# Preparing the weights inside the first sublayer instead of ahead of it

### What does this kernel compute?

```python
x = L0_attn_a_u                       # (16, 2048, 1024) fp32
x = x + attn_a(layernorm(x))          # W_in, 3-tap conv, gate, 4-tap conv, gate, W_out
x = x + ffn(layernorm(x))             # W1 (4096x1024), gelu, W2 (1024x4096)
x = x + attn_b(layernorm(x))          # W_qkv, causal softmax attention
x = x + ffn(layernorm(x))             # the same W1 and W2

def bitlinear(x, W, b):               # both matmuls of ffn
    w_scale = clip(mean(abs(W)), EPS)              # one number for the tensor
    Wq = clip(round(W / w_scale), -1, 1) * w_scale # -1, 0 or 1 times the scale
    x_scale = clip(max(abs(x), axis=-1), EPS)
    xq = clip(round(x * (127 / x_scale)), -128, 127) * (x_scale / 127)
    return einsum('bnd,hd->bnh', xq, Wq) + b
```

### What was edited?

The block of preparation ahead of the sublayers is gone. W_in is still cast first, now with the stores on the GpSimd queue behind each load. All else is cut into slices that are emitted within attn_a of sequence 0: 2 slices after each of the 16 normalized tiles, 2 ahead of each group of 4 column chunks in a window, 3 ahead of each output tile, and the rest behind the last output tile. A slice is one scan chunk, one W_qkv tile, or one 128x1024 piece of ternary W1 or W2, with its own load, transposes and store. W2 is now built in 32 pieces. `winb` takes one column chunk per load (`WG = 1`, 256 KB) instead of four (1024 KB), in both sequences. The ffn that follows waits for all the stores.

```diff
...
+    WC = [None, None]
+
+    def emit_prep_lite(wqload):
         for part in range(3):
             for i in range(DC):
                 par = i % 2
                 wq_s = wqload[:, par * D:(par + 1) * D]
-                dep = [wc_prev[par]] if wc_prev[par] else []
+                dep = [WC[par]] if WC[par] else []
                 ldc = dma("gpsimd", wq_s, W_in[i * 128:(i + 1) * 128, part * D:(part + 1) * D], deps=dep)
...
+                stc = dma("gpsimd", win_s[i * 128:(i + 1) * 128, part * D:(part + 1) * D], wq_s, deps=[ldc])
+                WC[par] = stc
+
+    prep_done = [l_bin, l_sw, l_sb, l_iw, l_ib, l_bqk, l_bo, l_bv, l_id, l_ca,
+                 o_ones_b, o_ones_f, o_half]
+    PH = {"stq": None, "bw1": None, "bw2": None, "ws1i": None, "ws2i": None}
+    st1_list = []
+    st2_list = []
...
+        def mk_scan(src, par, st, acc, scol_c):
+            def go():
+                gd = [SCG[par]] if SCG[par] else []
+                ld = dma("sync", wscan[:, par * 1024:(par + 1) * 1024], src, deps=gd)
+                rs = P.op("vector", (lambda e: e.reduce_sum(scol[:, scol_c:scol_c + 1],
+                          wscan[:, par * 1024:(par + 1) * 1024], AX, apply_absolute_value=True)),
+                          deps=[ld, st["prev"]], fence=True)
+                SCG[par] = rs
+                st["prev"] = P.op("vector", (lambda e: e.tensor_add(acc[:], acc[:], scol[:, scol_c:scol_c + 1])),
+                                  deps=[rs], fence=True)
+            return go
...
+        s1_sl = [mk_scan_init(st_s1, accv)] + [mk_scan(W1v[:, a:a + 1, :], a % 2, st_s1, accv, 0)
+                                               for a in range(H // 128)]
+        s2_sl = [mk_scan_init(st_s2, accv2)] + [mk_scan(W2v[:, a:a + 1, d0 * 1024:(d0 + 1) * 1024],
+                                                        (a * 4 + d0) % 2, st_s2, accv2, 1)
+                                                for a in range(D // 128) for d0 in range(4)]
...
+        QG = {0: None, 1: None}
+
+        def mk_wq(i):
+            def go():
+                wq_s = wqload2[:, 0:D]
+                dep = [QG[0]] if QG[0] else []
+                ld = dma("gpsimd", wq_s, W_qkv[i * 128:(i + 1) * 128, :], deps=dep)
+                qs = qstage[:, 0:DC * 128]
+                ev = transpose_blocks(
+                    lambda bb, wq_s=wq_s: wq_s[:, bb * 128:(bb + 1) * 128], DC,
+                    (lambda e, j, hi, ps, qs=qs: e.copy(qs[:, j * 128:hi * 128], ps[:, 0:(hi - j) * 128])),
+                    [ld] + dep, batch=True)
+                stq = dma("gpsimd", wqkvT_s.rearrange("(dc p) e -> p dc e", p=128)[:, :, i * 128:(i + 1) * 128], qs, deps=[ev])
+                QG[0] = stq
+                PH.setdefault("stqs", []).append(stq)
+            return go
+
+        TG = {0: None, 1: None}
+        SG = {0: None, 1: None}
+        TP = [None]
+
+        def mk_tern(W_ap, wskey, i, qc, store_ap, out_list):
+            def go():
+                wtern, ternb, tB2, tstage = (bufs["wtern"], bufs["ternb"],
+                                             bufs["tB2"], bufs["tstage"])
+                par = (i * 4 + qc) % 2 if W_ap is W2 else i % 2
+                w_s = wtern[:, par * 1024:(par + 1) * 1024]
+                t_s = ternb[:, par * 1024:(par + 1) * 1024]
+                wsi = ws1i_pp if wskey == "ws1i" else ws2i_pp
+                gd = [TG[par]] if TG[par] else []
+                ld = dma("gpsimd", w_s, W_ap[i * 128:(i + 1) * 128, qc * 1024:(qc + 1) * 1024], deps=gd)
+                a = P.op("vector", (lambda e: e.tensor_scalar(t_s, w_s, wsi[:, 0:1], 0.5, OP.mult, OP.is_gt)),
+                         deps=[ld, PH[wskey], TP[0]])
+                b = P.op("vector", (lambda e: e.tensor_scalar(tB2[:, 0:1024], w_s, wsi[:, 0:1], -0.5, OP.mult, OP.is_lt)),
+                         deps=[ld, PH[wskey], TP[0]])
+                t = P.op("vector", (lambda e: e.tensor_sub(t_s, t_s, tB2[:, 0:1024])), deps=[a, b])
+                TP[0] = t
+                TG[par] = t
+                ts = tstage[:, par * 1024:(par + 1) * 1024]
+                sgd = [SG[par]] if SG[par] else []
+                ev = transpose_blocks(
+                    lambda bb, t_s=t_s: t_s[:, bb * 128:(bb + 1) * 128], 8,
+                    (lambda e, j, hi, ps, ts=ts: e.copy(ts[:, j * 128:hi * 128], ps[:, 0:(hi - j) * 128])),
+                    [t] + sgd, batch=True)
+                stv = dma("gpsimd", store_ap, ts, deps=[ev])
+                SG[par] = stv
+                out_list.append(stv)
+            return go
+
+        t1v = t1_s.rearrange("(dc p) h -> p dc h", p=128)
+        t2v = t2_s.rearrange("(hc p) d -> p hc d", p=128)
+        tern1 = [mk_tern(W1, "ws1i", i, 0, t1v[:, :, i * 128:(i + 1) * 128], st1_list)
+                 for i in range(H // 128)]
+        tern2 = [mk_tern(W2, "ws2i", i, qc, t2v[:, qc * 8:(qc + 1) * 8, i * 128:(i + 1) * 128], st2_list)
+                 for i in range(D // 128) for qc in range(4)]
+
+        L1 = []
+        a1, a2, a3 = list(s1_sl), list(s2_sl), [mk_wq(i) for i in range(EC3)]
+        while a1 or a2 or a3:
+            for a in (a1, a2, a3):
+                if a:
+                    L1.append(a.pop(0))
+        L2 = ([mk_tail(st_s1, accv, ws1_pp, ws1i_pp, "ws1i", H * D)] + tern1 +
+              [mk_tail(st_s2, accv2, ws2_pp, ws2i_pp, "ws2i", H * D),
+               mk_bw("bw1", "ws1i", b1w_row, b1_row, l_b1r),
+               mk_bw("bw2", "ws2i", b2w_row, b2_row, l_b2r)])
+        L3 = tern2
...
             trs.append(last)
+            if hook:
+                hook(2)
         return trs
...
-             rsb("winb", [128, 2 * 4 * D], BF16) as winb, \
+             rsb("winb", [128, 2 * 1 * D], BF16) as winb, \
...
-                WG = 4
+                WG = 1
                 state_lw = None
                 for c in range(EC3):
+                    if hkw and c % 4 == 0:
+                        hkw(2)
                     ps, psn = (psA, "psA") if c % 2 == 0 else (psB, "psB")
                     wb = (c // WG) % 2
                     ci = c % WG
                     if ci == 0:
                         state_lw = dma("sync", winb[:, wb * WG * D:(wb + 1) * WG * D],
                                        win_s.rearrange("(dc p) e -> p dc e", p=128)[:, :, c * 128:(c + WG) * 128],
-                                       deps=[wc_last] + ([win_prev[wb]] if win_prev[wb] else []))
+                                       deps=list(WC) + ([win_prev[wb]] if win_prev[wb] else []))
...
-          with rsb("woutb", [128, DC * D], BF16) as woutb:
+          with rsb("woutb", [128, DC * D], BF16) as woutb, ExitStack() as es2:
+            if hky:
+                bufs = hk["bufs"]
+                bufs["wtern"] = es2.enter_context(rsb("wtern", [128, 2 * 1024], F32))
+                bufs["ternb"] = es2.enter_context(rsb("ternb", [128, 2 * 1024], BF16))
+                bufs["tB2"] = es2.enter_context(rsb("tB2", [128, 1024], BF16))
+                bufs["tstage"] = es2.enter_context(rsb("tstage", [128, 2 * 1024], BF16))
             lwo = dma("gpsimd", woutb[:], W_out.rearrange("(dc p) e -> p dc e", p=128), deps=[y_last])
             for i in range(NT):
+                if hky:
+                    hky(3)
...
+            if hk.get("flush"):
+                hk["flush"]()
...
-                                deps=[st1] + list(start_deps)))
+                                deps=st1_list + list(start_deps)))
...
+            gate = (list(last_stores) if first_phase else last_stores[-1:]) + extra_gate
+            extra_gate = []
             tds = None if first_phase or len(last_stores) != NT else list(last_stores)
             first_phase = False
             P.set_gate(gate)
...
+                    def hk1(n):
+                        for _ in range(n):
+                            if Q["L1"]:
+                                Q["L1"].pop(0)()
+
+                    def hk2(n):
+                        for _ in range(n):
+                            if Q["L1"]:
+                                Q["L1"].pop(0)()
+                            elif Q["L2"]:
+                                Q["L2"].pop(0)()
+
+                    def flush():
+                        for Lk in ("L1", "L2", "L3"):
+                            while Q[Lk]:
+                                Q[Lk].pop(0)()
+
+                    done = fn(cur_src, dst, gate, tile_deps=tds,
+                              hooks={"ln": hk1, "win": hk1, "y": hk2,
+                                     "bufs": bufs, "flush": flush})
+                    extra_gate = st1_list + st2_list + PH["stqs"] + WC
```

More of the change, by code:

```diff
@@ L485, in ln_transpose_all, with build_prep2, mk_scan_init, mk_tail @@
-    def ln_transpose_all(src_ap, start_deps, xlnT, tile_deps=None):
+                stc = dma("gpsimd", win_s[i * 128:(i + 1) * 128, part * D:(part + 1) * D], wq_s, deps=[ldc])
[5 more added lines that the diff above has]
+    st2_list = []
+    def build_prep2(bufs):
```

(93 more changed lines are left out.)

### What does the profiler show before the change?

One profiled execution on the slowest core, in us unless ns is written; L12 is line 12 of the kernel. 1 busy time (PEld: TensorE's weight loads), 2 busy tenths in 40 slices (PEclk: granted clock), 3 DMA queues, 4 the chain that ended last, 5 costly groups with the idle time before them and its releaser, 6 DMA issues.

```text
span 7642.8 us, 62996 instructions; the slowest of 8 cores (7561.2 to 7642.8 us)
## 1 busy us (share of the span) xinstructions
PE 4285.1 (56%) x21256; PEld 1872.0 (24%) x21256; DVE 2078.7 (27%) x2751; ACT 1963.0 (26%) x3864; POOL 49.6 (1%) x96
## 2 busy tenths in 40 slices
PE   1024973555465963555465874556466774565466
PEld 0012321222222321222222331222222321222222
DVE  0454113444201022444201202444201122444300
ACT  1035521333102221333201540333200411333200
POOL 1000000000000000000000000000000000000000
PEclk9999976777787976777787987777788886777788
DMA  5654233111322113111222335111222213111222
GB/s 101 204 191 160 72 118 130 41 34 34 105 80 97 41 66 110 33 34 41 91 81 97 100 102 173 34 34 34 91 88 85 56 66 113 34 34 42 80 88 80
DMA packets 328271, 629.28 MB, mean 82 GB/s; under 512 B 67730, under 2 KB 198930, under 8 KB 317715
## 3 DMA queue, kind: packets, MB, share of 16 engines
q1 hardware_dynamic: 313140, 574.91, 22.8%
q0 software_dynamic: 14816, 50.34, 2.8%
HBM read 478.37 MB, written 163.58 MB: 84 GB/s over the span
## 4 chain that ended last, share of the span: by engine, by line
PE 50%; DMA 19%; ACT 12%; DVE 9%; issue 6%; SPq 3%; another core or an unknown queue 1%; ACTq 0%; DVEq 0%; POOLq 0%; POOL 0%
PE psA L742 8%; PE psC L852 7%; PE psB L742 7%; DMA hiTb<-hiT_s 6%; PE psD L852 6%; DMA xring<-xscr_a 5%; ACT hB L774 3%; PE psA L554 2%; SPq L255 2%; PE psB L554 2%; ACT hstage L808 2%; DMA wscan<-W 2%; DMA xring<-x_in 2%; PE psA L896 1%; PE psT L300 1%
## 5 line engine op out<-in xcount | busy, mean ns | idle before, releaser
L852 PE MATMUL psC<-t2b,hiTb 128*128 128x512 bf16 x2048 | 569.6, 447 | 645.7 <-DMA hiTb<-hiT_s 645.7
L300 PE MATMUL psT<-identt,xib 128*128 128x128 bf16 x256 | 37.4, 300 | 1379.9 <-DVE xib L726 1379.9
L742 PE MATMUL psA<-t1b,xiT 128*128 128x512 bf16 x2048 | 590.4, 440 | 57.3 <-ACT xiT L729 57.2
L761 DVE TENSOR_REDUCE colA<-hB 128x1 f32<-128x4096 f32 x64 | 282.9, 4420 | 1032.6 <-ACT hB L749 1032.6
L742 PE MATMUL psB<-t1b,xiT 128*128 128x512 bf16 x2048 | 519.5, 399 | 0.0
L852 PEld LDWEIGHTS psC<-t2b,hiTb 128*128 128x128 bf16 x2048 | 223.2, 111 | 979.0 <-issue 819.9
L852 PE MATMUL psD<-t2b,hiTb 128*128 128x512 bf16 x2048 | 453.1, 379 | 0.0
L860 DVE SCALAR_TENSOR_TENSOR oring<-psC,ws_pp,xring 128x512 f32<-128x512 f32 x64 | 48.0, 751 | 1226.9 <-PE psC L856 1226.9
L300 PEld LDWEIGHTS psT<-identt,xib 128*128 128x128 bf16 x256 | 22.2, 126 | 1390.6 <-issue 1390.6
L274 ACT ACT_TABLE_LOAD x3 | 3.8, 1283 | 1305.0 <-DVE colA L273 1305.0
L749 ACT ACTIVATE hB<-psA,ws_pp 128x512 f32<-128x512 f32 x256 | 176.0, 688 | 537.8 <-PE psA L746 537.7
(11 more groups left out here) (183 smaller groups left out, 6114.4 us busy)
## 6 DMA issues: line engine op xcount, KB each, us to landing
xring<-xscr_a SPq DMA_DIRECT2D x192, 512.0 KB, 3.9
hiT_s<-hstage SPq DMA_DIRECT2D x512, 128.0 KB, 2.0
hiTb<-hiT_s SPq DMA_DIRECT2D x64, 1024.0 KB, 6.3
winb<-win_s SPq DMA_DIRECT2D x60, 1024.0 KB, 5.2
wscan<-W SPq DMA_DIRECT2D x64, 512.0 KB, 4.1
xring<-x_in SPq DMA_DIRECT2D x64, 512.0 KB, 4.1
xscr_a<-oring SPq DMA_DIRECT2D x64, 512.0 KB, 2.9
t1b<-t_s SPq DMA_DIRECT2D x16, 2048.0 KB, 16.6
```

The lines of the kernel that those rows point to most:

```text
L300: (lambda e, b=b, j=j, ps=ps: e.matmul(ps[:, (b - j) * 128:(b - j + 1) * 128], src_fn(b), identt[:], start=True, stop=True)),
L742: P.op("tensor", (lambda e, dcc=dcc, hc2=hc2, ps=ps: e.matmul(ps[:, 0:512], xiT[:, dcc * 128:(dcc + 1) * 128], t1b[:, dcc * H + hc2 * 512: ...
L761: h1 = P.op("vector", lambda e, pA=pA, hs=hs: e.reduce_max(pA, hs, AX, apply_absolute_value=True), deps=gel, fence=True)
L852: P.op("tensor", (lambda e, hcc=hcc, eh=eh, ps=ps, slh=slh: e.matmul(ps[:, 0:512], hiTb[:, slh * H + hcc * 128: slh * H + (hcc + 1) * 128] ...
```

### What were the times without the change?

| what | value |
|---|---|
| time, median of 3 | 7646.66 us (7644.4 to 7687.03) |
| profiled execution: its time / span | 7644.4 us / 7642.8 us |
| spans of the cores | 7561.2 to 7642.8 us |
| busy share PE / DVE / ACT / POOL | 56% / 27% / 26% / 1% |
| last store of prepared weights issued | 612.68 us |
| first x tile of the first sublayer requested | 639.15 us |
| normalizing 16 tiles, then first window | 639 to 715 us |
| load of W_out, after the last window | 1068.01 us |
| output projection: first and eleventh later store | 1090.19 and 1155.12 us, for 10 steps 6.5 us each |
| mean granted TensorE clock of the 8 cores | 0.804 to 0.812 |

### What happened to the run time?

Slower: a run takes 7.9% more time than it did.

The kernel after takes 8202.82 us (median of 12 runs, 8167.51 to 8273.82), the kernel before took 7627.42 us beside it. The ratio is 1.079, with a 95% interval of 1.075 to 1.083: 7.9% slower, where 7910 us were forecast (7770 to 8050). Some executions of a kernel fall into a slower state and are left out of the ratio, but not out of the medians, whose quotient is 1.075.

What follows compares the result with a forecast made beforehand. TensorE was taken to bound attn_a's long windows (301 of 317 us), serial chains the hidden preparation; ternary pieces cost most. 7647 + 180 (later ffn) + 90 (sequence 1) = 7917; forecast 7910 us, 8 in 10 between 7770 and 8050.

Steps and rivals of the forecast that it cites:

- this mechanism: Ternary pieces: next load queued behind this piece's store, nothing prefetched; 9.8 us a piece, 627 us for 64.
- The second cause: Windows of attn_a, one chunk per winb load: 0.75 us lost per chunk, 72 us over 96, some 20 in the short window.
- The failed step: Windows of sequence 0: 15 us for the slices, within the growth from 353 to 460 us.
- first window earlier by: Ahead of attn_a: W_in ready at about 150 us, ten tile chains of 10.5 us, first window at 255 instead of 715.
- windows of sequence 0 longer by: Windows of attn_a, sequence 0: 353 us become 460 with small winb loads and slices, so the W_out load comes at 715.
- W_out load to ffn longer by: After the windows: 64 pieces take 627 us covering 12 output tiles, 4 bare tiles 26; ffn near 1370 instead of 1190.
- sequence 1 longer by: Windows of sequence 1: loses about 90 us and gains nothing.
- The strongest way to a faster kernel: Pieces at 6 us (243 us less) and small winb loads hidden (180 less) give 7490 us; faster by over 1%: 0.08.

### Why the direction was right and the size too small

**Main cause.** The change made the kernel 7.9% slower (medians 8202.82 and 7627.42 us) because it turned the building of the ternary W1 and W2 into a serial chain with nothing to hide behind. Each of the 64 pieces is loaded, compared, transposed, evicted and stored before GpSimd issues the next load, since that load stands behind the store in the same queue; a round takes 11.2 us. The stretch from the W_out load to the first ffn grew from 125 to 757 us on core 0. It holds 16 output tiles that took 6.5 us each before, so there were some 100 us of other work to overlap; in the kernel before the same pieces took 212 us with no other work beside them. With nothing changed but the order, the next load ahead of this piece's store, the stretch took 454 us; with the stores on the SyncE queue it took 386 us and the kernel 7851.52 us. That last time is about the 7880.88 us of the kernel before with nothing changed but the small winb loads, so with the stores moved the change gains nothing and costs nothing beyond those loads. The forecast had this mechanism, and the runs bear it out.

The Trainium skill, "DMA: Bandwidth & Descriptors", section "Anatomy of one DMA — SWDGE (gpsimd) path", says that a DMA's wait for a semaphore takes place on the sequencer that issues it, not in the DMA engines. This trace agrees: GpSimd stood 9.73 us ahead of the store, and the load, whose buffer had long been free, followed right behind it. The same page, section "Issuing engines are not separate DMA queues", says that DMAs of all issuing engines run on the same 16 engines, so that another issuer saves issue time only. With the stores on SyncE the loads indeed landed hardly faster (4.8 against 5.0 us), but core 0 gained 333 us (8158 to 7825), more than the 58 us that the issue of 64 stores takes (64 times 0.91): what another queue gives here is freedom from the wait ahead, and there the measurement goes beyond the page.

**The second cause**, also in the forecast: winb loads of one column chunk. The forecast took 90 us per sequence; with this alone in the kernel before, the windows took 449 us in each sequence instead of 335 and 331, and the kernel 235 us more. Each chunk's matmuls take about 2 us, and its load can only start when the matmuls two chunks back end. The 256 KB load lands in 3.2 us, while the load of four chunks, 1024 KB, landed in 5.1 us on the same core. The same page of the Trainium skill, section "Bandwidth", advises DMAs of 1 MiB and more, from measurements of loads issued from GpSimd. These SyncE loads agree in the direction: 256 KB in 3.2 us are 82 GB/s, 1024 KB in 5.1 us are 206.

**The failed step.** In the windows of sequence 0 the forecast let all slices of preparation together cost 15 us, with no working shown. They cost 133 us (582 us against the 449 of small winb loads alone). Without the scan slices in the windows these took 476 us, so 106 of the 133 go with the scans; the other 27 are left for the W_qkv slices, which no run took out alone. A scan load stands in the SyncE queue ahead of the winb loads. Where a W1 and a W2 chunk are scanned in a pair, both use the same half of the buffer, and the second load waits until the first has landed and been summed. One such wait held the winb load back 4.2 us and left TensorE idle for 7.1 us, and the matmuls behind the gap ran at half the pace (3.57 against 1.89 us for eight). Groups of four chunks with a pair ahead took 18.1 us instead of 12.0, those with a single scan load 12.9 instead of 12.5, and 89 of the 106 us fall to the 15 groups with a pair. The forecast has no term for what a load that waits does to the loads behind it in SyncE's queue, although it charged just that to GpSimd's queue. The kernel before had no scan next to a winb load, but the shared half can be read in the diff.

**Smaller misses.** On core 0, against the forecast:

| term | forecast | measured | what was off |
|---|---|---|---|
| first window earlier by | 460 | 413 | the last W_in store was issued at 160 us (166 on core 5), not 150; W_qkv tiles came 10.5 us apart with one normalized tile between them, but 16.8 with two (core 5) |
| windows of sequence 0 longer by | 107 | 247 | slices 133 instead of 15, winb 114 instead of 92 |
| W_out load to ffn longer by | 533 | 632 | a piece takes 11.2 us, not 9.8 |
| sequence 1 longer by | 90 | 116 | winb load |
| sum | +270 | +582 | |

All four terms erred the same way. Of the 312 us between the two sums the slices in the windows are 118, the ternary stretch 99, the winb loads of both sequences 48 and the first window 47. The time lies 153 us above the range, more than any one of them. In the piece, the load until the first comparison was taken as 3.9 us from W1 loads of the kernel before, which had no small stores beside them, and took 5.3; two hand-overs between engines of 0.45 and 0.6 us were booked as 0.3 together; the three passes (2.2 for 2.5) and the transposes and evictions (1.75 for 2.2) were a little shorter than forecast. The spacing of the W_qkv tiles shows in GpSimd's timeline of core 5, kernel after, three stores in a row (10.53 and 16.75 us apart):

```profile
173.51 0.92 POOL L255 DMA_DIRECT2D wqkvT_s<-p_qstage  x1 [6.27 <-ACT colA L274]
...
184.04 0.91 POOL L255 DMA_DIRECT2D wqkvT_s<-p_qstage  x1 [5.70 <-ACT colB L275]
...
200.79 0.91 POOL L255 DMA_DIRECT2D wqkvT_s<-p_qstage  x1 [12.21 <-ACT colB L275]
```

The strongest way to a faster kernel that the forecast named, pieces at 6 us and hidden winb loads, did not come about in either half: the pieces took 11.2 us, and the windows of sequence 1 took 447 us instead of 331.

Why the load takes 5.3 us is open: it kept 4.8 to 5.3 us of landing in all orders that were tried, against 3.6 for the W1 tiles of the kernel before, and no run separated the small stores (256 bytes to a run), the load on the memory and the queue.

### What carries over to other kernels?

Work that is moved under other work must bring its own overlap: ask what its chain takes when every load waits for the store before it, and how long the stretch is that is to cover it. Put a load ahead of the store of the step before, or on a queue where no store waits; the order alone was worth 303 us here. Where two streams of loads share a double buffer, see that neighbours in the queue get different halves: here they got the same, and the wait held back a third stream. And count what a change takes to make room: the smaller winb buffer cost 235 us over both sequences, while the new scratch buffers serve sequence 0 only (that they are the reason for the smaller buffer is read from the diff, not shown).

### What was not expected of the hardware?

- The granted clock of the stretch in which the ternary pieces are built reads 0.56 on average (0.5 of full speed is the 1.2 GHz level, 1.0 the 2.4 GHz level), right after windows at 0.83, with TensorE busy 153 of 757 us. In the stretch ahead of the first window of the kernel before it reads 1.00 with TensorE busy 109 of 703 us. Yet four 128x128 transposes took 0.58 to 0.59 us in both places, and 0.39 us in the windows of the kernel after (463.53 us, core 0). The reading of 1.00 ahead of the first dense stretch did not go with faster matmuls.
- A gap on TensorE can cost more than its length. Behind an idle time of 7.12 us eight matmuls took 3.57 us, against 1.89 ahead of it; the granted clock read 0.50 behind the gap (451.8 to 456 us) and 1.00 ahead of it (437 to 444.75 us). Behind the gaps of 1.18 and 0.51 us in the same lines they still took 1.89. Over the windows of sequence 0 the granted clock rose from 0.83 to 0.90 without the scan slices, and TensorE's busy time fell from 337 to 315 us for the same matmuls (a few records are missing): about 22 of the 106 us that the scans cost.
- Most of a small winb load's time does not scale with its size: 256 KB landed in 3.2 us, 1024 KB in 5.1 us. 768 KB more took 1.9 us, or 0.6 us for each 256 KB, so about 2.6 of the 3.2 us would be left for a very small load of this kind (an estimate from the two; the short load also has runs of 256 bytes instead of 1024).
